# A feed-forward bias shift computed in two halves, behind two query projections

### What does this kernel compute?

```python
def _L0_cond_ref(x, attn_bias, mask, g_in, null_attn_bias, null_kv, Wq, Wkv, Wo, g_out):
    xn = layernorm(x, g_in)
    q = (xn @ Wq).reshape(b, n, H, DH).transpose(0, 2, 1, 3) * scale
    kv = xn @ Wkv                      # one key and value head for all 16 query heads
    ...                                # null key and value, bias, causal and padding masks
    attn = jax.nn.softmax(sim, axis=-1)
    out = jnp.einsum('bhij,bjd->bhid', attn, v)
    return layernorm(out.transpose(0, 2, 1, 3).reshape(b, n, INNER) @ Wo, g_out)

def _L0_ffn_ref(x, ln_gamma, ln_beta, fc1_q, fc1_scales, fc1_bias, fc2_q, ...):
    h = (x - mu) * jax.lax.rsqrt(var + EPS) * ln_gamma + ln_beta
    y = jax.nn.silu(h @ dequant(fc1_q, fc1_scales) + fc1_bias)
    return x + 0.5 * (y @ dequant(fc2_q, fc2_scales) + fc2_bias)

x = x + _L0_ffn_ref(_L0_cond_ref(x, ...), ...)   # x: 8 batches of 256 x 256, float32
```

### Which lines change?

The job BT becomes two jobs. Half 0 multiplies chunk 4 and runs in slot 3 B, behind the query projection Q 0 of batch 1; half 1 multiplies chunk 5 and runs in slot 4 B, behind Q 1. Both use bank 1 (before: bank 0), each one half of it, with 32 equal columns per block in place of 64. Each half waits only for its own chunk, and so do the loads of chunks 6 and 7. VectorE adds the two halves one after the other, at the end of pair 5 in place of pair 4.

```diff
     0: [(1, "A", "Q", 1, 0, 2), (2, "A", "Q", 2, 0, 0), (2, "A", "Q", 3, 0, 1), (2, "A", "X", 0, -1, 0),
-        (3, "B", "Q", 0, -1, 2), (4, "A", "BT", 0, 0, 0), (4, "B", "Q", 1, -1, 2),
+        (3, "B", "Q", 0, -1, 2), (3, "B", "BT", 0, 0, 1), (4, "B", "Q", 1, -1, 2), (4, "B", "BT", 1, 0, 1),
         (5, "B", "Q", 2, -1, 0), (6, "B", "KV", 0, -1, 1)],
...
-SHIFT_COLS = 512 // FM
+SHIFT_COLS = 256 // FM
...
                 if c >= 6:
-                    sp.wait_ge(full["BT"], 1)
+                    sp.wait_ge(full["BT"], c - 5)
...
-                            dve.wait_ge(b1_done, 1)
+                            dve.wait_ge(b1_done, KD)
...
             def shift_column():
-                dve.wait_ge(full["BT"], 1)
-                v.tensor_tensor(b1_col[:, :], G_ps[bank_of("BT", 0, 0)][:, ::SHIFT_COLS], b1_col[:, :],
-                                ALU.add).then_inc(b1_done, 1)
+                dve.wait_ge(full["BT"], KD)
+                for kd in range(KD):
+                    if kd > 0:
+                        dve.wait_ge(b1_done, kd)
+                    v.tensor_tensor(b1_col[:, :], G_ps[bank_of("BT", 0, 0)][:, kd * N:(kd + 1) * N:SHIFT_COLS],
+                                    b1_col[:, :], ALU.add).then_inc(b1_done, 1)
...
-                    if ("BT", 0, b, bank_of("BT", 0, 0)) in early:
+                    if ("BT", 1, b, bank_of("BT", 1, 0)) in late:
                         shift_column()
...
                 before = bank_before(kind, j, c, b)
+                if kind == "BT" and j == 1:
+                    before = None
...
-                    pe.wait_ge(chunk_deq, 2)
+                    pe.wait_ge(chunk_deq, j + 1)
                     for m in range(FM):
-                        for kd in range(KD):
-                            last = mm(bank[:, m * SHIFT_COLS:(m + 1) * SHIFT_COLS],
-                                      w_raw[kd][:, m * P:(m + 1) * P],
-                                      bet_col[:, kd:kd + 1].broadcast_to([P, SHIFT_COLS]),
-                                      start=kd == 0, stop=kd == KD - 1)
+                        last = mm(bank[:, j * N + m * SHIFT_COLS:j * N + (m + 1) * SHIFT_COLS],
+                                  w_raw[j][:, m * P:(m + 1) * P],
+                                  bet_col[:, j:j + 1].broadcast_to([P, SHIFT_COLS]), start=True, stop=True)
```

More of the change, by code:

```diff
@@ L76 @@
     B + 1: []}
-PER = {"F2": 2, "W": 2, "X": 1, "Q": 4, "HT": 1, "F1": 4, "KV": 1, "BT": 1}
+PER = {"F2": 2, "W": 2, "X": 1, "Q": 4, "HT": 1, "F1": 4, "KV": 1, "BT": 2}
 G_BANKS = 3
```

### What did one profiled run look like?

How to read it: one execution, slowest core, us unless ns; L and a number is a source line. 1 busy time by engine, 2 the same in 40 slices (tenths; PEclk the granted TensorE clock), 3 DMA queues, 4 the chain that set the end, 5 groups by cost and what they waited for, 6 DMA issues and landing times.

```text
span 459.6 us, 10844 instructions
## 1 busy us (share of the span) xinstructions
PE 411.8 (90%) x3244; PEld 363.8 (79%) x3244; DVE 361.9 (79%) x1226; ACT 310.2 (67%) x976; POOL 238.6 (52%) x289
## 2 busy tenths in 40 slices
PE   5676997786999999899989999999989999959996
PEld 5575985575988978798878788888879788849895
DVE  4476589879797898969896989789887978488555
ACT  2386579647788577956886688758795788358313
POOL 4259245446365627744566455563674376443244
PEclk9569599798899999999999999999999999979999
DMA  7642060100000010001000010001000000000000
GB/s 238 236 173 92 5 202 2 49 1 0 2 28 2 13 35 29 0 0 46 26 0 0 11 34 26 0 11 34 26 0 11 11 23 1 13 13 2 24 23 24
DMA packets 12763, 16.85 MB, mean 37 GB/s; under 512 B 2368, under 2 KB 10816, under 8 KB 12608
## 3 DMA queue, kind: packets, MB, share of 16 engines
q1 hardware_dynamic: 11872, 14.59, 9.8%
q10 hardware_dynamic: 864, 1.92, 1.2%
HBM read 14.41 MB, written 2.10 MB: 36 GB/s over the span
## 4 chain that ended last, share of the span: by engine, by line
PE 39%; DVE 25%; issue 17%; ACT 7%; POOL 7%; DMA 2%; DVEq 1%; SPq 0%; ACTq 0%; POOLq 0%
PE G_ps L1097 8%; PE G_ps L1099 7%; PE G_ps L1098 7%; DVE score L924 6%; PE O_ps L1226 5%; PE T_ps L1210 4%; POOL score L475 3%; DVE scratch L824 3%; DVE pT L948 3%; ACT score L634 3%; PE S_ps L1191 2%; PE S_ps L1196 2%; DVE score L939 2%; DMA scratch<-in_wq 2%; DVE o_l L953 2%
## 5 line engine op out<-in xcount | busy, mean ns | idle before, releaser
L634 ACT ACTIVATE score<-score,neg_max 128x129 f32<-128x129 f32 (+1 forms) x256 | 113.6, 447 | 39.6 <-DVE neg_max L924 39.2
L475 POOL TENSOR_TENSOR score<-maskrow,bias 128x386 f32<-128x386 f32 x128 | 118.6, 951 | 11.0 <-PE T_ps L1210 9.6
L924 DVE CUSTOM_DVE_ANT_0 score<-S_ps,score 128x129 f32<-128x129 f32 (+1 forms) x256 | 76.2, 352 | 20.4 <-PE S_ps L1197 20.3
L505 POOL TENSOR_TENSOR y_l<-scratch,y_h 128x512 fp32r<-128x512 f32 x28 | 36.0, 1287 | 87.9 <-ACT y_h L627 87.9
L643 ACT ACTIVATE score<-score,rdenom 128x128 f32<-128x128 f32 (+1 forms) x128 | 51.2, 449 | 35.6 <-DVE rdenom L932 35.6
L1226 PE MATMUL O_ps<-pT,v_live 128*64 128x256 f32 (+1 forms) x512 | 58.4, 350 | 13.0 <-DVE o_l L953 12.5
L1226 PEld LDWEIGHTS O_ps<-pT,v_live 128*64 128x64 f32 x512 | 33.7, 140 | 32.8 <-issue 20.9
L1210 PE MATMUL T_ps<-ident,score 128*128 128x128 f32 x384 | 55.0, 281 | 5.1 <-DVE score L939 4.5
L939 DVE TENSOR_SCALAR score<-score,rdenom 128x128 f32<-128x128 f32 (+1 forms) x128 | 57.2, 488 | 2.3
L1210 PEld LDWEIGHTS T_ps<-ident,score 128*128 128x128 f32 x384 | 45.1, 146 | 6.6 <-issue 6.4
L634 ACT ACTIVATION_READ_ACCUMULATOR score<-score,neg_max 128x1 f32 x256 | 48.3, 189 | 0.0
(11 more groups left out here) (115 smaller groups left out, 1179.7 us busy)
## 6 DMA issues: line engine op xcount, KB each, us to landing
xs<-in_x SPq DMA_DIRECT2D x8, 256.0 KB, 2.7
scratch<-in_q SPq DMA_DIRECT2D x4, 512.0 KB, 3.5
scratch<-in_s SPq DMA_DIRECT2D x4, 512.0 KB, 4.4
scratch<-in_x SPq DMA_DIRECT2D x8, 256.0 KB, 2.7
out_rows<-out_sb SPq DMA_DIRECT2D x16, 128.0 KB, 1.7
bias<-in_bias_rows SPq DMA_DIRECT2D x1, 1544.0 KB, 7.5
scratch<-in_wq SPq DMA_DIRECT2D x2, 512.0 KB, 10.9
scratch<-in_wo SPq DMA_DIRECT2D x2, 512.0 KB, 3.5
```

Of the source, the lines that this page charges most:

```text
L475: g.tensor_tensor(score[:, h % RING, :], maskrow[:, :], bias[:, h, :], ALU.subtract).then_inc(score_bias, 1)
L634: a.activation(score[:, s, c:c + w], score[:, s, c:c + w], ACT.Exp, bias=neg_max[:, s, qt:qt + 1], scale=-1.0, accum_out=denom[:, s, qt:qt ...
L924: v.tensor_tensor_reduce(out=score[:, s, c:c + w], in0=S_ps[i][:, s0:s0 + w], in1=score[:, s, c:c + w], scale=1.0, scalar=3.0e38, op0=ALU. ...
```

### What were the times without the change?

| | before |
|---|---|
| median of 3 runs | 458.59 us (457.52 to 459.97) |
| span of the profiled execution | 459.6 us |
| TensorE (PE) busy | 411.8 us, 90% |
| VectorE (DVE) busy | 361.9 us, 79% |
| ScalarE (ACT) busy | 310.2 us, 67% |
| GpSimd (POOL) busy | 238.6 us, 52% |
| the shift's matmuls (L1155) | 49.0 to 56.0 us of the span |

### What did the forecast say?

VectorE, busy nearly without a gap from its shift of scores at 61.62 us, was taken to set the end; starting that shift likeliest 1.6 us earlier, with matmul work unchanged, led to 457.0 us, 8 times in 10 between 454.2 and 459.6.

### Did it help?

Slower: a run takes 0.7% more time than it did.

| | before | after |
|---|---|---|
| median, 20 runs each | 459.05 us (454.77 to 462.50) | 460.63 us (458.72 to 463.26) |
| mean of the 20 | 458.24 us | 460.48 us |
| span of the profiled execution | 459.6 us | 459.3 us |
| PE, DVE, ACT busy in it | 411.8, 361.9, 310.2 us | 410.7, 361.5, 310.0 us |

The ratio is 1.007 (95% interval 1.0041 to 1.0099): slower, by less than 1%. The ratio compares fast executions alone, which leaves out the two longest of the 20 times of before (462.09 and 462.50 us); the ratio of the means of all times is 1.0049.

What follows compares the result with a forecast made beforehand.

Steps and rivals of the forecast that it cites:

- The first half costs nothing in the gap at pair 3: After pair 3's query projection, TensorE idles 2.06 us; the first half needs 1.8 us there, so it is free.
- The next projection waits for q_split until about 52.6 us, and TensorE then idles some 4 us: Next query projection needs the bank q_split empties at 52.57 us; without the old block, TensorE idles some 4 us.
- At half clock VectorE's shift of scores starts at 61.6 us, at full clock at 57.5 us: Projection, half shift, values, scores from 52.6 us: full clock starts VectorE's shift 4.1 us earlier, half clock gains nothing.
- Half clock for the projection at least, full clock for part of the rest, likeliest 1.6 us earlier: After the new idle stretch: half clock at least for the projection, full for part of the rest; likeliest 1.6 us earlier.
- The sum: From 52.6 us, projection, half shift, values, scores: 1.4 + 1.8 + 0.8 + 0.9 us full clock, 2.6 + 3.5 + 1.4 + 1.5 half.
- The way to the other side is a low clock moved over the work of pairs 5 and 6, 461 us: Low clock moves later, covering pairs 5 and 6's scores and projections: 461 us; slower by over 0.5% given 0.12.
- The split addition adds about 0.2 us: Adding the halves separately was claimed to add about 0.2 us, off the waits.
- The earlier loads of the second feed-forward weight: Loading the second feed-forward weights earlier was claimed worth nothing, as VectorE is the busy engine there.

### Why was the prediction wrong?

Forecast were 457.0 us and most likely no change or a gain; measured are 460.63 us and a loss of 0.4 to 1.0%.

**The main cause.** The change takes the shift's matmuls out of a wait that they had covered. The query projection of slot 4 B cannot start before VectorE has emptied its bank (q_split, 52.5 us), and before the change the shift ran up to that moment (to 52.7 us in the execution with the clock up) or past it (56.0 us). Now TensorE idles 4.15 us there, its clock falls from 2.4 to 1.2 GHz (granted clock 1.00 to 0.50), and the projection, the second half of the shift (3.46 us), the values (1.55 us) and the scores run at half speed, all on the path to VectorE's next shift of scores (the instruction that reads a pair's new scores and adds their bias), which starts at 61.92 us. With that idle stretch filled by 34 transposes that nobody reads, and nothing else changed, the clock stayed at 1.00 and the kernel took 456.92 us in place of 460.63 us (ratios to before 0.998 and 1.007).

**Why that is a loss against the kernel before.** Its times form groups. In one traced execution of it (span 459.6 us) the clock falls at 46 us, after an idle gap of 2.06 us; the shift then takes 7.06 us and VectorE's shift of scores starts at 61.62 us. In the other (453.0 us) the clock holds through the same gap; the shift takes 3.76 us and VectorE starts at 56.67 us. Of 74 executions, 23 took 454.4 to 456.3 us and the rest 457.2 to 462.5 us; that the former are those in which the clock holds rests on one trace of each kind and on the mean clocks of the others. The changed kernel gives up the short kind: in both of its traces the clock fell, and none of its 30 times is below 458.4 us. Against the execution with the clock up it starts VectorE's shift of scores 61.92 - 56.67 = 5.25 us later: 4.05 us by the clock and 1.2 us by the order, measured with the clock up in both. Against the one with the clock down it is 0.3 us later. At the next pair both distances are 0.4 us longer (67.23 against 61.58 and 66.54 us), as the two additions of the halves stand there on VectorE's path. So the loss is 5.65 us in some 3 of 10 executions and 0.69 us in the rest, by these traces, and together 2.2 us, as between the means. The times alone say about the same: the 30 of the changed kernel have a mean of 460.8 us, the 23 short ones of the kernel before 455.2 us, the other 51 459.8 us.

The steps, one by one:

- "The first half costs nothing in the gap at pair 3": right. It took 1.87 us (1.8 forecast), left 0.35 us of the gap, and the clock did not fall there.
- "The next projection waits for q_split until about 52.6 us, and TensorE then idles some 4 us": right, 52.58 us and 4.15 us.
- "At half clock VectorE's shift of scores starts at 61.6 us, at full clock at 57.5 us": right within 0.4 us (61.92 us; with the stretch filled 57.87 us, where the 0.36 us by which that execution was late before are taken off).
- "Half clock for the projection at least, full clock for part of the rest, likeliest 1.6 us earlier": wrong. In the first trace of the changed kernel the clock stayed at 0.50 from 52 to 62 us, over all of the rest, and in its second trace to 64 us. This is the first step that failed; it turns a gain of 1.6 us into a loss of 0.3 us.
- The sum was set against one traced execution of the kernel before, of 459.6 us, with the clock down: the second step that failed. The forecast took the half clock at 46 us for a property of that kernel. A second trace of it has the same gap with the clock at 1.00 and a span of 453.0 us. So the old block of 7.06 us was no steady price to be won back, and the kernel had more to lose than the traced execution showed. The three times of it that were known before the forecast, 457.5 to 460.0 us, held none of the short kind.
- "The way to the other side is a low clock moved over the work of pairs 5 and 6, 461 us": right in part and near in its time. The low clock did cover the values and scores ahead of VectorE's shift of scores of pair 5 (values 1.55 us, against 0.87 us in the first trace of the kernel before), but it did not reach pair 6: in the first trace of the changed kernel it was back at 62 us.
- "The split addition adds about 0.2 us": too small. The two additions take 0.36 us, and VectorE's shift of scores of pair 6 starts 0.4 us further behind than that of pair 5.
- The earlier loads of the second feed-forward weight were forecast to be worth nothing. No run tried them alone, so this is not shown.

The Trainium skill, "TensorE: Matmul & The Clock Gate", section "What's actually happening", states that the activity window behind the clock is free-running and does not reset when a kernel starts, and that the point at which a starting kernel's clock rises varies with it from run to run. The two traces of the kernel before show such a variation further in, with a fall at 46 us in one and none there in the other; that the free-running window is the reason for it no run here shows.

### What carries over to other kernels?

A block of matmuls that looks like a cost on the critical path may be covering a wait: before moving it, ask when the next matmul behind it could start without it. If the answer leaves TensorE idle, move the block to the front of that wait, not behind the work that waits; with the second half put ahead of the projection the kernel took 457.19 us in place of 460.63 us, which is 0.5% less than the kernel before beside it (interval 0.2 to 0.8%). And where a kernel's times form groups, take traces of both before a change is priced, since one trace shows only one of the clocks.

### What did the runs show of the hardware?

- With the same instructions and the same idle gap of 2.06 us, the clock fell in one traced execution and not in another; at the next shift of scores the two were 4.95 us apart, and their spans, 459.6 and 453.0 us, 6.6 us.
- The clock can fall while TensorE works: in the kernel before with its first gap filled, it fell near 50.4 us (granted clock 0.59 from 50 to 52 us, TensorE busy throughout), within the shift, which ran from 48.41 us for 5.30 us.
- A clock that had fallen stayed down while TensorE was busy without a break: in the changed kernel the granted clock was 0.50 in every window from 54 to 62 us, with TensorE busy for 2.00 us of each 2.00 us.
- Halving the moving columns of these float32 matmuls from 64 to 32 saved nothing: at full clock 32 records took 3.76 us and 16 records 1.87 us, 117 ns each in both.
